# Reordering the starts and ends of the two attention stages of a two-layer attention and mixture-of-experts kernel

## The chip, the cores and the metric

The kernel runs on one core of a Trainium2 chip. TensorE (PE) multiplies matrices, VectorE (DVE), ScalarE (ACT) and GpSimd (POOL) work elementwise, SyncE (SP) issues most of the transfers; each engine follows its own list of instructions, and they meet at semaphores. The metric is the device time of one execution in microseconds (us).

## The reference

Sixteen sequences of 512 tokens, 128 wide, pass through attention, experts, attention, experts; each of the four adds the layer norm of its result, taken on layer-normed input, to `x`:

```python
x = x + _layernorm(_L0_attn_ref(_layernorm(x), ...))
x = x + _layernorm(_L0_ffn_ref(_layernorm(x), ...))
x = x + _layernorm(_L1_attn_ref(_layernorm(x), ...))
x = x + _layernorm(_L1_ffn_ref(_layernorm(x), ...))
```

Both attentions are causal with 16 heads of 8 numbers. Layer 0 takes keys and values from a latent of 32 after a gelu; layer 1 has plain projections and adds a bias that falls with the distance of the tokens. The first experts (8, hidden size 512, silu) take the two best of a softmax router for each token, behind a mixing matrix; the second (14, hidden size 256, gelu) also take the best two, with weights normed to one. All is float32.

## The kernel before

A sequence is a unit: four tiles of 128 tokens. Each layer runs attention over its 16 units, then a table of the experts' tiles, then the experts.

**A body.** `sweep` calls a body for n = -2 (layer 1: -3) to 18 on each engine, the middle ones in a hardware loop, with three buffers (`NB`) in turn. Body n has 16 slots. It computes the scores, exponentials and products with the values of unit n, the row maxima of unit n+1, the projections of unit n+2 and the routing of units n-2 and n-3. So the first unit is projected in body -2; in body -1 its maxima are taken while unit 1 is projected, slot by slot in turn; and only body 0 has scores.

**A projection.** DVE norms the unit (`xn`, L537) and PE projects it. To keep float32 accuracy in bfloat16 products, POOL and DVE split q and k into three bfloat16 parts: POOL casts the first (L653) and subtracts it (`rest`, L659), DVE casts the second (L582), POOL writes the third (L664). SP writes the parts to DRAM (`stack_dram`, L749), six transfers, and reads them back in another arrangement into `q_stack` and `k_stack` (L790, L791), four transfers of 512 KB. `stack_dram` exists once: SP writes the parts of unit n+2 only after the loads of unit n+1 have landed. Sixteen of its 64 rows, for q and for k, hold constants (the causal bias), copied in from two inputs (L801, L802) at the start of each layer.

**Zeros.** Half of `k_stack` must hold zeros, and `v_aug` zeros and a column of ones. DVE sets the one (L598, L599) and POOL the other (L675, L677), at slot 1 of body -2 in each layer, since the experts' weights use that memory in between.

**Maxima.** PE forms score groups in PSUM (`m_ps`, L213 and L218), DVE reduces each to row maxima (L493); halfway and at the end a maximum is split in parts, turned by PE, and loaded through DRAM.

**Routing and table.** POOL scatters every unit's rows into `sorted_in` (L1218), sorted by expert. After the last unit PE counts the experts' rows (L1523 to L1531) and DVE makes the table (L1540 to L1564). POOL sets a block of padding rows to zero with a row number in each (`table_gpsimd`, L1570, L1573, in the memory of `probs`) and writes one block of 128 rows behind each expert's rows by indirect transfers (L1578): 8 in layer 0, 14 in layer 1. Further spare rows of zeros are written by SP at the start of each layer (L795, L796). In layer 0 PE also folds a bias into the experts' (64 matmuls, L1781), ahead of the table. Then SP loads the experts' rows tile by tile (L1509), after all scatters, padding and spare rows have landed; PE turns them (L1379) and multiplies (L1387, L1397), with the weights that DVE copies for each tile (L1452).

**Start of layer 1.** Each unit first collects what layer 0's experts gave it: SP loads the rows (L1281, L1282), DVE sums them (L1237), and takes statistics for a layer norm, whose factor POOL computes (L1271, L1273), before DVE adds it to `x` (L1265). In a loop body this stands in slots 8 to 15.

Of the kernel before, what the change touches and what calls it, by code (L numbers as in the profile page):

```python
# [48 lines left out]
class Attention:  # L49
# [9 lines left out]
    def __init__(self, stack, ctx, nc, x_sb):  # L59
# [9 lines left out]
        self.k_stack = sb("k_stack", [P, NB, 2, PAIRS, T], BF16)  # L69

        self.v_aug = sb("v_aug", [P, NB, TT, H, 32])
        self.probs = sb("probs", [P, 4, 2, T])
        self.xn = sb("xn", [P, TT, C])
        self.xn_t = sb("xn_t", [P, T])
        self.gelu = sb("gelu", [64, T])
        self.part = sb("part", [P, 2, 3, T], BF16)
        self.full = sb("full", [P, 2, T])
        self.rest = sb("rest", [P, T])
        self.neg_max = sb("neg_max", [P, 2, TT, 8])
        self.max_rest = sb("max_rest", [P, TT, 8])  # L80
        self.max_part = sb("max_part", [P, 2, TT, 3, 8], BF16)
        self.max_t = sb("max_t", [24, 2, T], BF16)
        self.quad = sb("quad", [P, T])
# [6 lines left out]
        self.rstd = sb("rstd", [P, 2, TT])  # L90
        self.minus_mean = sb("minus_mean", [P, TILES])
        self.square_sum = sb("square_sum", [P, 2, TT])
# [37 lines left out]
def sweep(eng, body, first):  # L130
# [3 lines left out]
    for n in range(first, lo):  # L134
        body(n, n % NB)
# [3 lines left out]
    for n in range(hi, B + 3):  # L139
        body(n, n % NB)  # L140


def attention_tensor(pe, nc, A, W, R, Q=None):
# [6 lines left out]
    def body(n, turn):  # L150
# [3 lines left out]
        if has(n - 1) and (not isinstance(n, int) or n >= 1):  # L154
            free = (A.out_ready, TT * now - 1)
        elif n > 0:
            free = (R.less_ready, n - 2)
        else:
            free = (A.v_ready, now + 2) if n > -2 else None
# [141 lines left out]
        for slot in range(SLOTS):  # L301
            groups = schedule[slot] if has(n + 1) else []
# [30 lines left out]
            if slot == 2 and has(n + 2):  # L333
                free = project_x()
            if slot == 3 and has(n + 2) and layer == 0:
                free = project_latent()
            if slot == 4 and has(n + 2):
                free = project_q()
            if slot == 5 and has(n + 2):
# [8 lines left out]
            if slot == 9 and has(n + 1):  # L348
# [3 lines left out]
            if slot == 11 and has(n + 2):  # L352
# [11 lines left out]
def attention_scalar(act, nc, A, W, R, Q=None):  # L364
# [4 lines left out]
    def body(n, turn):  # L369
# [40 lines left out]
        for slot in range(SLOTS):  # L410
# [3 lines left out]
            if slot == 10 and has(n + 1):  # L414
# [6 lines left out]
            if slot == 12 and has(n + 2):  # L421
# [5 lines left out]
            if slot == 3 and has(n + 2):  # L427
# [5 lines left out]
            if slot == 4 and has(n + 2) and layer == 0:  # L433
                act.wait_ge(A.gelu_full, now + 3)
                do(A.gelu[:, :], W.misc[0:64, :], ACT.Gelu, bias=W.bkd[:, :]).then_inc(A.gelu_ready, 1)
            if slot == 5 and has(n + 2):
                take_whole(0, W.bq[:, :] if layer == 0 else None, A.q_full, A.q_ready)
            if slot == 6 and has(n + 2):
# [5 lines left out]
            if slot == 0 and has(n + 2) and layer == 1:  # L444
# [32 lines left out]
def attention_vector(dve, nc, A, W, R, Q=None):  # L477
# [5 lines left out]
    def body(n, turn):  # L483
# [66 lines left out]
        for slot in range(SLOTS):  # L550

            groups = schedule[slot] if has(n + 1) else []
# [10 lines left out]
            if slot == 0 and has(n + 2) and layer == 0:  # L563
# [1505 lines left out]
```

## Time and profile before

| | |
|---|---|
| time, median of three runs | 2603.86 us (2601.8 to 2605.97) |
| the profiled execution | 2605.13 us, its span 2603.3 us |
| mean granted TensorE clock | 0.922 |
| PE busy | 2084.4 us (80%) |
| DVE busy | 1755.1 us (67%) |
| ACT busy | 1457.4 us (56%) |
| POOL busy | 1089.6 us (42%) |
| instructions | 62821 |

Busy shares are means over stages that are not alike. In order of time there are: loading and folding of constants up to about 20 us, layer 0's attention up to about 1007 us, its table up to 1037 us, its experts up to 1304 us, then layer 1's attention up to about 2230 us, its routing and table up to 2296 us, its experts up to about 2510 us, and a last collection of the results. Between the sixteen units of a layer PE is nearly always busy; at the starts and ends it is not.

### The profile page before, as it was taken

The numbers are of one execution on the slowest core, as the hardware profiler recorded it, in microseconds if no ns is written. First come the engines' busy times: TensorE is split into PE (matmuls) and PEld (weight loads), VectorE is DVE, ScalarE is ACT, GpSimd is POOL, SyncE is SP. The second block draws the span as 40 slices with busy tenths as digits, with TensorE's granted clock in tenths as the row PEclk, the third lists the DMA queues.
The fourth block names the chain that finished last, engine by engine and source line by source line (L and its number), as shares of the span: only waits on it lengthen the run. The fifth ranks groups of instructions, "written<-read, shape, count | busy, mean of one in ns | idle before, by whom it ended". The sixth has DMA issues, their size and how long they took to land. (4 is left out here: it accounts for less than half of the span.)

```text
span 2603.3 us, 62821 instructions
## 1 busy us (share of the span) xinstructions
PE 2084.4 (80%) x17788; PEld 1336.3 (51%) x17788; DVE 1755.1 (67%) x5211; ACT 1457.4 (56%) x3386; POOL 1089.6 (42%) x1245
## 2 busy tenths in 40 slices
PE   2799999898999974999916999998989999269840
PEld 1355555455555543999903555555545554157730
DVE  3677777777777732555546788888888875345558
ACT  0366666666666651777702666665656666146644
POOL 1112434343434445777721213333333332556655
PEclk9899999999999985999956999999999999579975
DMA  6233223342223222222234343334333430323345
GB/s 153 59 91 89 73 72 88 86 106 78 73 72 88 67 75 61 66 69 68 63 83 108 83 115 102 88 110 112 109 89 97 122 87 24 109 76 88 87 134 175
DMA packets 212524, 233.93 MB, mean 90 GB/s; under 512 B 30572, under 2 KB 191916, under 8 KB 204012
## 3 DMA queue, kind: packets, MB, share of 16 engines
q1 hardware_dynamic: 192236, 193.55, 28.3%
q0 software_dynamic: 17792, 36.76, 4.5%
q8 instruction: 132, 2.16, 0.4%
q14 instruction: 124, 1.02, 0.1%
q10 hardware_dynamic: 2240, 0.44, 0.1%
HBM read 127.98 MB, written 103.72 MB: 89 GB/s over the span
## 5 line engine op out<-in xcount | busy, mean ns | idle before, releaser
L493 DVE TENSOR_REDUCE neg_max<-m_ps 128x1 f32<-128x384 f32 (+3 forms) x1408 | 863.3, 638 | 289.2 <-PE m_ps L218 279.5
L377 ACT ACTIVATE probs<-s_ps 128x1024 f32<-128x1024 f32 (+3 forms) x1024 | 693.9, 703 | 427.4 <-PE s_ps L180 413.8
L218 PE MATMUL m_ps<-k_stack,q_stack 128*128 128x128 bf16 (+3 forms) x2048 | 517.5, 308 | 0.0
L180 PE MATMUL s_ps<-q_stack,k_stack 128*128 128x512 bf16 (+3 forms) x2048 | 507.2, 303 | 0.0
L213 PE MATMUL m_ps<-causal_sb,ident_sb 128*128 128x128 bf16 (+2 forms) x1408 | 355.0, 252 | 141.6 <-DVE neg_max L493 83.0
L178 PE MATMUL s_ps<-ident_sb,causal_sb 128*128 128x128 bf16 x2048 | 411.4, 222 | 33.7 <-ACT probs L377 19.7
L196 PE MATMUL o_ps<-probs,v_aug 128*32 128x512 f32 (+3 forms) x4096 | 382.8, 446 | 0.1
L1486 POOL DMA_INDIRECT token_out<-x_out,x_ids x278 | 297.2, 1069 | 154.6 <-issue 89.8
L1218 POOL DMA_INDIRECT sorted_in<-route_rows,route_row x256 | 256.3, 1001 | 242.4 <-DVE route_row L1063 145.0
L1420 ACT ACTIVATE x_hidden<-s_ps,x_tile 128x128 f32<-128x128 f32 x828 | 242.8, 366 | 123.0 <-PE s_ps L1387 85.6
L213 PEld LDWEIGHTS m_ps<-causal_sb,ident_sb 128*128 128x128 bf16 x1408 | 138.1, 98 | 289.5 <-DVE neg_max L493 214.2
L178 PEld LDWEIGHTS s_ps<-ident_sb,causal_sb 128*128 128x128 bf16 x2048 | 197.5, 99 | 120.7 <-ACT probs L377 56.5
L180 PEld LDWEIGHTS s_ps<-q_stack,k_stack 128*128 128x128 bf16 x2048 | 201.4, 98 | 95.2 <-issue 12.5
L1387 PE MATMUL s_ps<-x_rows_t,x_tile 128*128 128x128 f32 x1656 | 246.3, 286 | 3.2 <-ACT x_hidden L1420 1.4
L218 PEld LDWEIGHTS m_ps<-k_stack,q_stack 128*128 128x128 bf16 x2048 | 194.7, 100 | 73.1 <-issue 8.8
L1397 PE MATMUL m_ps<-x_tile,x_hidden 128*128 128x128 f32 x1656 | 230.7, 275 | 0.2 <-DVE x_out L1462 0.2
L1387 PEld LDWEIGHTS s_ps<-x_rows_t,x_tile 128*128 128x128 f32 x1656 | 209.7, 194 | 20.4 <-issue 4.4
L1397 PEld LDWEIGHTS m_ps<-x_tile,x_hidden 128*128 128x128 f32 x1656 | 207.9, 193 | 0.4 <-issue 0.4
L664 POOL TENSOR_TENSOR part<-rest,part 128x512 bf16<-128x512 f32 x64 | 74.6, 1165 | 247.4 <-DVE part L582 247.4
L1460 DVE SCALAR_TENSOR_TENSOR x_ids<-x_rows,x_tile 128x1 uint32<-128x1 f32 x278 | 75.5, 271 | 131.6 <-PE m_ps L1397 126.5
L196 PEld LDWEIGHTS o_ps<-probs,v_aug 128*32 128x32 f32 x4096 | 81.4, 108 | 110.9 <-issue 59.6
L1452 DVE COPY x_tile<-x_weights 128x643 f32 (+1 forms) x139 | 87.8, 632 | 71.9 <-issue 71.1
(212 smaller groups left out, 2870.2 us busy)
## 6 DMA issues: line engine op xcount, KB each, us to landing
q_stack<-stack_dram SPq DMA_DIRECT2D x64, 512.0 KB
k_stack<-stack_dram SPq DMA_DIRECT2D x64, 512.0 KB
stack_dram<-part SPq DMA_DIRECT2D x64, 384.0 KB
x_rows<-sorted_in SPq DMA_DIRECT2D x278, 65.0 KB
stack_dram<-part SPq DMA_DIRECT2D x64, 256.0 KB
stack_dram<-part SPq DMA_DIRECT2D x64, 128.0 KB
route_shared<-token_out SPq DMA_DIRECT2D x16, 512.0 KB, 4.1
last_got_sb<-token_out SPq DMA_DIRECT2D x16, 512.0 KB, 4.0
```

What stands on the lines that cost most here:

```text
L178: mm(bank[:, 0:P], W.causal[:, :], W.ident16[:, :], start=True, stop=False, skip_group_check=True)
L180: last = mm(bank[:, 0:T - kt * P], A.k_stack[:, cur, half, pair, kt * P:(kt + 1) * P], A.q_stack[:, cur, pair, kt * P:T], start=False, sto ...
L196: last = mm(W.o_ps[32 * c:32 * c + 32, kt * P:T], A.v_aug[:, buf, kt, 4 * j + c, :], A.probs[:, g % 4, half, 0:T - kt * P], start=(kt == 0 ...
L213: mm(bank[:, :, keys - P:keys], W.ident16[:, :], W.causal[:, :].unsqueeze(1).to_broadcast([P, heads, P]), start=True, stop=False, skip_gro ...
L218: last = mm(bank[:, h - h0, :], A.q_stack[:, nxt, pair, qt * P:(qt + 1) * P], A.k_stack[:, nxt, half, pair, 0:keys], start=False, stop=(h ...
L377: do(A.probs[:, g % 4, :, 0:T - kt * P], W.s_ps[:, 2 * (g % 2):2 * (g % 2) + 2, 0:T - kt * P], ACT.Exp, scale=SCALE).then_inc(A.probs_read ...
L493: v.tensor_reduce(A.neg_max[:, ph, qt, h0:h0 + heads], W.m_ps[:, g % 2, 0:heads * (qt + 1) * P].rearrange("p (h k) -> p h k", h=heads), AX ...
L1218: pool.indirect_dma_start(W.sorted_in, bass.IndirectOffsetOnAxis(ap=R.row[:, turn, t, j:j + 1], axis=0), R.rows[:, turn, t, :], None).then ...
L1387: last = mm(W.s_ps[:, i, f * P:(f + 1) * P], X.tile[:, (k + 1) % 8, f * P:(f + 1) * P], X.rows_t[:, i, :], start=True, stop=True)
L1397: last = mm(W.m_ps[:, i, 0:C], X.hidden[:, (k - 1) % 4, f * P:(f + 1) * P], X.tile[:, (k - 1) % 8, F + f * C:F + (f + 1) * C], start=(f == ...
L1420: last = nc.scalar.activation(X.hidden[:, (k + 1) % 4, f * P:(f + 1) * P], W.s_ps[:, i, f * P:(f + 1) * P], func, bias=X.tile[:, (k + 1) % ...
L1486: pool.indirect_dma_start(W.token_out, bass.IndirectOffsetOnAxis(ap=X.ids[:, b:b + 1], axis=0), X.out[:, b, :], None).then_inc(X.out_writt ...
```

## The change

`k_stack` is zeroed once, by DVE's first two instructions of the program (`zero_keys`); `v_aug` by POOL's first two instructions, and in layer 1 again ahead of everything else of that layer (`set_values`). For that both arrays move to the end of the attention's memory, `k_stack` out of the experts' way.

Body -1 runs twice: first with its projections alone (`near=False`), then with its maxima and collections alone (`ahead=False`). `stack_dram` exists three times, so that writing the parts waits for loads two units further back. The constant rows are copied into each of the three: six copies of 256 KB at the start, and at the end of layer 0's attention three with layer 1's k rows; the wait for them moves to the first load of a stack. The spare rows of both layers are written at the end of layer 0's attention too. Units 0 and 1 of layer 1 are collected at slots 2 and 3.

The padding block is set in `v_aug`, at slot 0 of body 17, ahead of the last unit's scatters; its blocks are written by plain transfers whose row number the issuing engine loads into a register, half of them by SP, half by ACT. In layer 0 PE computes the table ahead of the fold.

```diff
     for n in range(first, lo):
-        body(n, n % NB)
+        if n == -1:
+            body(n, n % NB, near=False)
+            body(n, n % NB, ahead=False)
+        else:
+            body(n, n % NB)
...
+def collect_slots(n):
+    if isinstance(n, int) and n < -1:
+        return 2, 2, 2, 3, 3
+    return 8, 12, 13, 14, 15
...
-            if slot == 1 and isinstance(n, int) and n == -2:
-                v.memset(A.k_stack[64:P, :, 0, :, :].bitcast(F32), 0.0)
-                v.memset(A.k_stack[0:64, :, 1, :, :].bitcast(F32), 0.0).then_inc(A.rows_set, 1)
...
+            if slot == 0 and isinstance(n, int) and n == B + 1:
+                table_gpsimd(pool, nc, A, R, W)
...
-            if slot == 1 and isinstance(n, int) and n == -2:
-                g_.memset(A.v_aug[:, :, :, :, :], 0.0).then_inc(A.v_zeroed, 1)
...
-        if has(n + 2) and begun(LOADS * (now + 2)):
-            sp.wait_ge(A.stack_loaded, LOADS * (now + 2))
+        if ahead and has(n + 2) and begun(LOADS * now):
+            sp.wait_ge(A.stack_loaded, LOADS * now)
...
+                sp.wait_ge(A.rows_set, 1)
+                sp.wait_ge(A.rows_written, 16 * NB * (layer + 2))
...
-    sp.dma_start(W.stack_dram[0, ALIBI_ROW:64], W.q_rows).then_inc(A.rows_written, 16)
-    sp.dma_start(W.stack_dram[1, ALIBI_ROW:64], W.k_rows[layer]).then_inc(A.rows_written, 16)
-    sp.wait_ge(A.rows_written, 32 * (layer + 1))
...
+def stack_rows_sync(sp, A, W, layer):
+    for buf in range(NB):
+        if layer == 0:
+            sp.dma_start(W.stack_dram[buf, 0, ALIBI_ROW:64], W.q_rows).then_inc(A.rows_written, 16)
+        sp.dma_start(W.stack_dram[buf, 1, ALIBI_ROW:64], W.k_rows[layer]).then_inc(A.rows_written, 16)
...
-    for e in range(R.n):
-        pool.indirect_dma_start(W.sorted_in, bass.IndirectOffsetOnAxis(ap=R.pad_row[:, e:e + 1], axis=0),
-                                W.pads[:, e, :], None).then_inc(R.padded, 16)
+def table_pads(eng, nc, R, W, parity):
+    eng.wait_ge(W.pads_set, 2 * R.layer + 2)
+    eng.wait_ge(R.pad_ready, R.layer + 1)
+    for e in range(parity, R.n, 2):
+        row = eng.value_load(R.pad_row[0:1, e:e + 1], min_val=0, max_val=e * REGION + B * T)
+        eng.sem_inc(W.passed, 1)
+        eng.dma_start(W.sorted_in[bass.ds(row, P), :], padding_rows(R, W)[:, e, :]).then_inc(R.padded, 16)
...
+                    stack_rows_sync(sp, A, W, 1)
+                    for r in R:
+                        spare_rows_sync(sp, r, W)
+                table_pads(sp, nc, R[layer], W, 0)
...
+                table_tensor(pe, nc, R[layer], W)
                 if layer == 0:
                     fold_experts_tensor(pe, nc, R[0], X[0], W)
-                table_tensor(pe, nc, R[layer], W)
```

The order of instructions shows where the pieces went. First DVE in layer 0, before, from the norming of unit 0; `L527` begins unit 1's statistics.

```order
L537 TENSOR_SCALAR xn<-x_sb,minus_mean,rstd 128x128 x4
L598 MEMSET k_stack 64x3x2048
L599 MEMSET k_stack 64x3x2048
L582 CAST part<-rest 128x512 x2
L493 TENSOR_REDUCE neg_max<-m_ps 128x4 x2
L493 TENSOR_REDUCE neg_max<-m_ps 128x2
L527 BN_STATS stats<-x_sb 128x6 x4
```

The same stretch of DVE in the changed kernel.

```order
L553 TENSOR_SCALAR xn<-x_sb,minus_mean,rstd 128x128 x4
L598 CAST part<-rest 128x512 x2
L543 BN_STATS stats<-x_sb 128x6 x4
L548 BN_AGGR mean_var<-stats 128x2 x4
L586 TENSOR_SCALAR minus_mean<-mean_var 128x4
L553 TENSOR_SCALAR xn<-x_sb,minus_mean,rstd 128x128 x4
L598 CAST part<-rest 128x512 x2
L509 TENSOR_REDUCE neg_max<-m_ps 128x4 x2
```

The memsets are gone from between `xn` and the casts, and unit 1's norming and casts stand ahead of the first maximum.

Next SP from the last row load of layer 0's experts into layer 1, before (`in_q_rows` and `in_k_rows` are the constant rows, `kept_dram` and `token_out` what a unit collects).

```order
L1509 DMA x_rows<-sorted_in 128x130
L795 DMA sorted_in<-zeros_sb 128x14x128
L796 DMA sorted_in<-spare_sb 128x14x2
L801 DMA stack_dram<-in_q_rows 16x8192
L802 DMA stack_dram<-in_k_rows 16x8192
L1281 DMA route_shared<-kept_dram 128x4x128
L1282 DMA route_shared<-token_out 128x4x256
```

And now.

```order
L1545 DMA x_rows<-sorted_in 128x130
L1317 DMA route_shared<-kept_dram 128x4x128
L1318 DMA route_shared<-token_out 128x4x256
L1317 DMA route_shared<-kept_dram 128x4x128
L1318 DMA route_shared<-token_out 128x4x256
L777 DMA stack_dram<-part 128x3x512
```

The four transfers ahead of the first collection have left this place.

Last, POOL at the end of layer 1's attention, before: unit 14's last scatters, unit 15's factor and scatters, the padding.

```order
L1218 DMA sorted_in<-route_rows,route_row 118272x130 x7
L1082 TENSOR_SCALAR route_rstd<-route_square_sum 128x4
L1084 TENSOR_TENSOR route_rstd<-route_rstd,minus_half_sb 128x4
L1218 DMA sorted_in<-route_rows,route_row 118272x130 x16
L1570 MEMSET probs 128x1820
L1573 TENSOR_SCALAR probs<-numbers_sb,token_first_sb 128x14
L1578 DMA sorted_in<-probs,route_pad_row 118272x130 x14
```

And now.

```order
L1254 DMA sorted_in<-route_rows,route_row 118272x130 x7
L1613 MEMSET v_aug 128x1820
L1616 TENSOR_SCALAR v_aug<-numbers_sb,token_first_sb 128x14
L1118 TENSOR_SCALAR route_rstd<-route_square_sum 128x4
L1120 TENSOR_TENSOR route_rstd<-route_rstd,minus_half_sb 128x4
L1254 DMA sorted_in<-route_rows,route_row 118272x130 x16
L1522 DMA token_out<-x_out,x_ids 23552x128 x7
```

The memset and the row numbers stand ahead of unit 15's factor, and no padding transfer is left on POOL.

## Rows read from the trace of the kernel before

**Rows 1.** Windows: stretch, its length, busy (instructions) of PE, PEld, DVE, ACT, POOL, clock, DMA share, GB/s

```profile
62.00:101.00 39.00, 28.99 (x134) 11.69 (x134) 31.11 (x63) 5.19 (x8) 7.08 (x8) 0.82 0.27 72
107.00:112.00 5.00, 5.00 (x27) 2.87 (x26) 2.80 (x7) 1.66 (x3) 0.00 (x0) 0.50 0.00 0
112.00:120.00 8.00, 8.00 (x71) 4.10 (x69) 6.56 (x18) 5.06 (x8) 1.26 (x2) 0.95 0.03 8
200.00:300.00 100.00, 93.04 (x834) 52.13 (x833) 74.23 (x196) 65.55 (x139) 30.35 (x41) 1.00 0.27 70
1314.00:1316.00 2.00, 0.00 (x0) 0.00 (x0) 0.00 (x0) 0.00 (x0) 0.00 (x0) 0.50 1.93 133
1376.00:1418.00 42.00, 30.48 (x132) 13.21 (x132) 33.72 (x72) 4.26 (x6) 7.13 (x8) 0.66 0.40 102
```

**Rows 2.** Timeline, layer 0's start: start, duration, what ran [idle time before, what ended it]

```profile
13.40 0.28 DVE L1803 TENSOR_SCALAR token_first_sb<-partition_sb 128x1 f32<-128x1 f32 x3 [13.27 <-DMA columns_sb<-in_be]
21.98 5.79 DVE L537 TENSOR_SCALAR xn<-x_sb,minus_mean,rstd 128x128 f32<-128x128 f32 x4 [1.55 <-POOL rstd L646]
...
35.60 5.18 DVE L599 MEMSET k_stack<- 64x6144 f32 x1 [1.32 <-issue]
40.71 0.35 DVE L582 CAST part<-rest 128x512 bf16<-128x512 f32 x1
...
68.84 1.11 DVE L537 TENSOR_SCALAR xn<-x_sb,minus_mean,rstd 128x128 f32<-128x128 f32 x4
```

**Rows 3.** Timeline of POOL in the same stretch

```profile
21.89 5.23 POOL L675 MEMSET v_aug<- 128x6144 f32 x1
...
37.39 1.15 POOL L659 TENSOR_TENSOR rest<-full,part 128x512 f32<-128x512 f32 x1
```

**Rows 4.** Timeline of PE: the first maximum of unit 0, and of unit 1

```profile
62.07 0.61 PE L213 MATMUL m_ps<-causal_sb,ident_sb 128*128 128x512 bf16 x1 [20.39 <-DMA k_stack<-stack_dram]
...
106.82 0.61 PE L213 MATMUL m_ps<-causal_sb,ident_sb 128*128 128x512 bf16 x1 [5.93 <-DMA k_stack<-stack_dram]
```

**Rows 5.** Timeline of PE, layer 0's end

```profile
1003.75 13.79 PE L1781 MATMUL s_ps<-columns_sb,x_weights 128*128 128x1 f32 x64
...
1020.21 0.66 PE L1531 MATMUL misc<-route_marks,route_tiles 8*1 8x136 f32 x2
...
1037.42 0.85 PE L1387 MATMUL s_ps<-x_rows_t,x_tile 128*128 128x128 f32 x3
```

**Rows 6.** Timeline of DVE, then of SP, layer 0's end

```profile
1007.03 0.17 DVE L1066 TENSOR_TENSOR route_seen<-route_seen,route_new 128x8 bf16<-128x8 bf16 x1
...
1022.64 0.18 DVE L1791 TENSOR_TENSOR x_weights<-x_weights,s_ps 128x32 f32<-128x32 f32 x1
...
1026.20 0.77 DVE L1452 COPY x_tile<-x_weights 128x1157 f32 x1 [1.06 <-issue]
...
1034.06 1.50 SPq L1509 DMA_DIRECT2D x_rows<-sorted_in  x2
```

**Rows 7.** Timeline of SP, POOL and DVE, layer 1's start

```profile
1308.48 0.41 SPq L795 DMA_DIRECT2D sorted_in<-zeros_sb  x1
...
1320.87 0.39 SPq L1281 DMA_DIRECT2D route_shared<-kept_dram  x1
...
1347.39 1.15 POOL L659 TENSOR_TENSOR rest<-full,part 128x512 f32<-128x512 f32 x1
...
1354.81 0.35 DVE L582 CAST part<-rest 128x512 bf16<-128x512 f32 x1
```

**Rows 8.** Timeline of DVE, POOL and SP, layer 1's end

```profile
2262.25 0.24 DVE L1542 TENSOR_SCALAR route_pad_row<-route_rank,partition_sb 128x14 uint32<-128x14 f32 x1
...
2272.06 1.63 POOL L1570 MEMSET probs<- 128x1820 f32 x1
...
2291.12 0.96 POOL L1578 DMA_INDIRECT sorted_in<-probs,route_pad_row  x1 [0.30 <-issue]
2294.49 1.48 SPq L1509 DMA_DIRECT2D x_rows<-sorted_in  x2
```

More of the change, by code:

```diff
@@ L148, in attention_tensor, with body @@
     misc16 = W.misc[:, :].bitcast(BF16)
-    def body(n, turn):
+    def body(n, turn, ahead=True, near=True):
         now = n + first
@@ L347, in body @@
                 free = finish_y()
-            if slot == 9 and has(n + 1):
+            if slot == 9 and near and has(n + 1):
                 free = max_turned(0, now + 1)
@@ L351, in body @@
                 pe.wait_ge(A.v_set, layer + 1)
-            if slot == 11 and has(n + 2):
+            if slot == 11 and ahead and has(n + 2):
                 free = project_v()
@@ L367, in attention_scalar, with body @@
     first = layer * B
-    def body(n, turn):
+    def body(n, turn, ahead=True, near=True):
         now = n + first
@@ L443, in body @@
                 exps(slot, 0)
-            if slot == 0 and has(n + 2) and layer == 1:
+            if slot == 0 and ahead and has(n + 2) and layer == 1:
                 W.wait_for_x(act, layer, n + 2)
@@ L481, in attention_vector, with body @@
     schedule = max_schedule()
-    def body(n, turn):
+    def body(n, turn, ahead=True, near=True):
         now = n + first
@@ L562, in body @@
                 take_heads(3, now - 1)
-            if slot == 0 and has(n + 2) and layer == 0:
+            if slot == 0 and ahead and has(n + 2) and layer == 0:
                 W.wait_for_x(dve, layer, n + 2)
@@ L630, in attention_gpsimd, with body @@
     first = layer * B
-    def body(n, turn):
+    def body(n, turn, ahead=True, near=True):
         now = n + first
@@ L694, in body @@
                 rest(1)
-            if slot == 9 and has(n + 2):
+            if slot == 9 and ahead and has(n + 2):
                 last_part(1)
@@ L706, in body @@
                 scatter(pool, nc, R, W, n - 3, cur, TOP * TT - 1)
-            if slot == 13 and has(n + 3) and layer == 1:
+            if layer == 1 and near and has(n + 3) and slot == collect_slots(n)[2]:
                 collect_rstd(pool, nc, Q, W, n + 3)
@@ L716, in attention_sync, with body @@
     wide = PAIRS * T
-    def body(n, turn):
+    def body(n, turn, ahead=True, near=True):
         now = n + first
@@ L755, in body @@
             load_weights(sp, nc, R, X, W)
-        if has(n + 3) and layer == 1:
+        if near and has(n + 3) and layer == 1:
             collect_load(sp, Q, W, n + 3)
```

135 lines of the change are left out of this document (78 added, 57 removed).

## The prediction

> **What bounds the kernel now.** I read the windows first. In the loop, between 200 and 300 us, PE is busy 93.04 of 100 us at full clock [rows 1]: that part is bound by PE, and no instruction is taken from it, so I expect nothing there. The stages before and behind the loop are different. From 62 to 101 us PE is busy 28.99 of 39 us and DVE 31.11, and in layer 1 from 1376 to 1418 us 30.48 and 33.72 of 42 [rows 1]. There a chain of dependent steps sets the time, and what leaves the chain leaves the total. So I read four stages in the timelines, engine by engine, each time asking which wait ended last: layer 0's start [rows 2 to 4], its end [rows 5, 6], layer 1's start [rows 7] and its end [rows 8]. All times are of the profiled execution, 2605.13 us, which stands 1.27 above the median of 2603.86.
>
> **Layer 0's start.** Three things go from the chain.
> First, `xn` of unit 0 takes 5.79 us at 21.98, and the same four instructions take 1.11 at 68.84 [rows 2]. What differs is POOL's memset of `v_aug`, 5.23 us from 21.89 [rows 3]: DVE got nearly nothing done until it ended. With the memset at the program's start, 5.79 - 1.11 = 4.68 us go.
> Second, the cast of q's second part starts at 40.71, when the second memset of `k_stack` ends (35.60 + 5.18 = 40.78), though POOL's `rest` was ready at 37.39 + 1.15 = 38.54 [rows 2, 3]. That is 2.17.
> Third, from unit 0's first maximum (62.07) to unit 1's (106.82) are 44.75 us, the last 5.93 of them a wait for unit 1's `k_stack` [rows 4]. In the new order unit 1 is projected while unit 0's parts go through DRAM, where PE before was idle for 20.39 us [rows 4]. What stays is the reductions: DVE's 31.11 us less unit 1's `xn` (1.11) and two casts (0.35 each) are 29.3. With no more idle time than a first maximum's start (under 1 us) the stage takes 30.3. If all of DVE's idle time in the window, 39 - 31.11 = 7.89, stays, it takes about 37.2. I take 32.5, nearer the first, since the projection's waits, which made the gaps, leave with it: a gain of 12.25, within 7.5 and 14.5.
>
> Against that stand three costs. The two memsets on DVE now come first, each 5.18 + 1.32 = 6.50 us, 13.0 together, and DVE before waited until 13.27 for constants anyway [rows 2]; that cover is just enough, and I charge 0.3. But POOL's memset now runs beside them, and `xn` lost 4.68 us beside it; if the memsets lose as much, they end near 17.7 and all behind them is 4.4 later. `rest` (1.15) inside the second memset shows no harm, so I stay at 0.3.
> The six row copies, 1.5 MB, are issued by SP behind the load of `x` and ahead of unit 0's parts. At the 133 GB/s of a row copy in layer 1 [rows 1] they take about 12 us. If they begin near 27 (an estimate: twice the 13.27 us that the constants take, since `x` is loaded between), they end at 39; the parts, which the casts before finished from 41 on, will be ready from 41 - 7 = 34 on, and only the copies not yet done hold them. If the copies ran at half that rate they would end near 51, and hold back all by up to 12.7. And unit 1's second cast may be ready a little after unit 0's first maximum, with the reductions queued behind it on DVE. For both together I charge 1.0.
> Sum: 4.68 + 2.17 + 12.25 - 0.3 - 1.0 = **17.8** us gained, with bounds from a loss of 3 (all costs at their worst) to a gain of 21.
> On this step the Trainium skill, "DMA: Bandwidth & Descriptors", section "Queues, rings and completion order", speaks against the change: the descriptors of one queue are consumed in the order of its rings on each DMA engine, so the parts could not overtake the copies. No row here shows the two side by side; by that rule alone it would be rival B.
>
> **Layer 0's end.** Now the fold, 13.79 us from 1003.75, runs ahead of the table, whose last matmuls end at 1020.21 + 0.66 = 1020.87 [rows 5]; the first load of rows waits for the padding until 1034.06 and the experts' first product is at 1037.42 [rows 5, 6]. The table needs only the counts of unit 15, at 1007.03 + 0.17 [rows 6]. POOL's padding memset stands ahead of unit 15's factor now and delays these by about 1.5 (0.93 for 8/14 of layer 1's 1.63 [rows 8], as estimate 0.6 for the small operation). From fold to table end are 1020.87 - 1017.54 = 3.33. So the table ends near 1007.2 + 1.5 + 3.33 = 1012.0, the fold near 1025.8, and the scaling and the first copy of weights 1026.97 - 1022.64 = 4.33 later [rows 6], at 1030.1; I leave 0.9 for the product's own start. The padding, four transfers each on SP and ACT from 1010 on, is no longer last; the fold is. First product near 1031.0: **6.4** gained, within 4 and 8.
>
> **Layer 1's start.** SP issues the first collection at 1320.87, after four transfers that begin at 1308.48 [rows 7]; these are gone, and issued at the end of layer 0's attention, under PE's fold. 12.39. The memset of `v_aug` moves away from `xn` as in layer 0: 4.68. The cast starts at 1354.81, and `rest` ended at 1347.39 + 1.15 = 1348.54 [rows 7]: 6.27. The new costs are POOL's memset, now beside the sums of unit 0's collection, and unit 1's collection, now on DVE between `xn` and the cast: I charge 1.5 for both; they could be 6 if the whole memset fell on the sums. The maxima stage, 42 us with DVE busy 33.72 [rows 1], loses `xn` and the casts (1.8) and, as I choose, 2.5 of its 8.28 us of idle time; less than in layer 0, for unit 2's collection stays in it. 4.3, within 1.8 and 10.
> Sum: 12.39 + 4.68 + 6.27 - 1.5 + 4.3 = **26.1**, within 20 and 32.
>
> **Layer 1's end.** The load of the rows is issued at 2294.49, 2.41 behind the last of 14 padding transfers on POOL, 2291.12 + 0.96 [rows 8]. POOL's scatters end where its memset starts, 2272.06. With the padding off POOL, the load follows the last scatter: 2272.06 + 2 (memset and small operation, now ahead of the scatters) + 2.41 = 2276.5. The padding itself starts at the pad rows, 2262.25 + 0.24 + 2, and takes seven transfers per engine. Two row loads with their registers take SP 1.48 [rows 8], so 0.74 each is one bound; 2.4 each, about one landing, the other: 2269.7 to 2281.3, plus landing. Up to 1.4 each the scatters decide. 2294.49 - 2276.5 = 18.0; I take **17.5**, within 10 and 20.
>
> **Sum.** 17.8 + 6.4 + 26.1 + 17.5 = 67.8; 2605.13 - 67.8 = 2537.3, and less 1.27 **2536 us** as median. Behind these stages the loop and the experts start earlier and are as long as before. That the gain isn't given back in the loop rests on the first paragraph: its period is PE's, not that of anything which started late.
>
> **Rivals.**
> *B: the row copies hold the parts back.* For it: they are the only big transfers ahead of the parts, on one issuing engine. Against it: before, the two copies stood there as well and the parts were not late. Layer 0's start would gain 7 instead of 17.8: 2547.
> *C: a lower clock as the stages get denser or shift.* Right behind the stall before unit 1's maximum the clock was 0.50 (1.2 GHz) for 5 us with PE busy all the time, and 0.95 in the 8 us after it [rows 1]. If unit 0's body stays at 1.2 GHz for 10 us longer in both layers, it loses about 9.3 each (93.04% busy [rows 1], twice as long), 18.6 in all: 2555. Against it: the new order has fewer stalls of PE, and the stage at 0.66 mean clock shows no more DVE idle time (8.28 of 42) than that at 0.82 (7.89 of 39) [rows 1], so the maxima hardly feel the clock. The Trainium skill, "TensorE: Matmul & The Clock Gate", Part 1 "The HAM clock gate", says that the throttled clock is the default and activity releases it; the two rows agree.
> *D: padding by SP and ACT is slow,* at 2.4 us or more each. Only layer 1's end feels it, by 7: 2543. For it: each address goes through a register and the instruction waits for its value.
> *E, slower:* the clock stays at 1.2 GHz through whole units at the start of both layers. From unit 1's first maximum at 106.82 to the fold at 1003.75 [rows 4, 5] stand 17 bodies of 52.8 us, of which 93% are PE, so one at half clock costs about 49. The gain of 67.8 is used up by 1.4 such units; two of them, one in each layer, make 2536 + 98 = 2634. What would have to happen is that maxima without projections between them keep PE under what releases the clock, and that body 0 doesn't either; the row at 0.95 after 5 us speaks against it.
> *F, no change:* what starts earlier waits for something that doesn't move. In layer 0 that would be the landing of `x`, but the chain between 22 and 107 us shows waits on the chip's own steps alone.
>
> **How the numbers follow.** Forecast 0.62, B 0.17, C 0.12, D 0.04, E 0.03, F 0.02. The first's own range is 2525 to 2546, from terms partly at their bounds. With B, C and D the range is 2522 to 2560. A measurement of this kernel tells about 0.2% (5 us) from no change. Forecast, B, C and D are faster, 0.95; F is the same, 0.02; E is slower, 0.03.
>
> **What would show it.** Right: `xn` of unit 0 near 1.1 us in both layers; its q cast right behind `rest`; unit 0's first maximum near 56 us and unit 1's 32 behind it, with no long wait for `k_stack`; layer 0's experts' first product 6 us earlier behind its last unit; the first collection of layer 1 straight behind the experts' last output; the row load within 3 us of the last scatter at layer 1's end. Wrong in B: the parts' writes landing late, PE waiting for the first `k_stack` until after 60. Wrong in C or E: granted clock at 0.50 deep in body 0. Wrong in D: the row load released by padding, not by a scatter. Most would be off if DVE's first memsets ran longer than 13 us.

## The result and the profile after

The changed kernel takes 2536.75 us (median of four runs, 2535.24 to 2537.97) against 2603.64 for the kernel before: a ratio of 0.9738 with an interval of 0.9726 to 0.9751. The forecast was 2536, and the profiled execution lost 69.9 us where the sum of terms had 67.8. That agreement hides terms that were too small (unit 1's maxima, layer 1's start) and terms that were too large (both layers' ends), as the stages show. Each is the time between two events that both kernels have: the first maximum of unit 0 and of unit 1 in each layer (PE), the first product of layer 0's experts (PE), SP's first transfer behind them, and the first row load of layer 1's experts (SP).

| stage, in the profiled execution | before | after | gain | forecast |
|---|---|---|---|---|
| start to unit 0's first maximum | 62.07 | 57.07 | 5.0 | 5.55 |
| to unit 1's first maximum | 44.75 | 28.44 | 16.3 | 12.25 |
| to the experts' first product | 930.60 | 927.79 | 2.8 | 6.4 |
| to SP's first transfer behind the experts | 271.06 | 271.21 | -0.15 | 0 |
| to unit 1's first maximum, layer 1 | 110.68 | 82.68 | 28.0 | 26.1 |
| to layer 1's first row load | 875.33 | 859.28 | 16.05 | 17.5 |
| to the end of the span | 308.81 | 306.93 | 1.9 | 0 |

These are single executions. In the second profiled execution of the changed kernel (the last run below) the stage to unit 1's first maximum gains 14.1 and the one to the experts' first product 5.1. The last stage took 305.8 to 310.1 us in the runs below, so its 1.9 us can't be told from what differs between executions.

The timeline of the changed kernel at layer 0's start: `xn`, unit 0's first cast and unit 1's `xn` on DVE, then POOL, SP (the parts' writes and the first load of a stack) and PE's first maxima of units 0 and 1. They answer to [rows 2 to 4].

```profile
2.10 5.18 DVE L646 MEMSET k_stack<- 64x6144 f32 x1 [1.97 <-issue]
8.60 5.18 DVE L647 MEMSET k_stack<- 64x6144 f32 x1 [1.32 <-issue]
14.18 0.28 DVE L1851 TENSOR_SCALAR token_first_sb<-partition_sb 128x1 f32<-128x1 f32 x3 [0.40 <-DMA columns_sb<-in_be]
22.76 1.11 DVE L553 TENSOR_SCALAR xn<-x_sb,minus_mean,rstd 128x128 f32<-128x128 f32 x4 [1.55 <-POOL rstd L677]
34.68 0.43 DVE L598 CAST part<-rest 128x512 bf16<-128x512 f32 x1 [10.81 <-POOL rest L690]
41.47 1.11 DVE L553 TENSOR_SCALAR xn<-x_sb,minus_mean,rstd 128x128 f32<-128x128 f32 x4 [1.38 <-POOL rstd L677]
...
0.75 5.22 POOL L653 MEMSET v_aug<- 128x6144 f32 x1 [0.29 <-POOLq L2122]
...
36.42 5.04 SPq L777 DMA_DIRECT2D stack_dram<-part  x6
44.48 0.49 SPq L820 DMA_DIRECT2D q_stack<-stack_dram  x1
...
57.07 0.61 PE L229 MATMUL m_ps<-causal_sb,ident_sb 128*128 128x512 bf16 x1 [1.99 <-DMA k_stack<-stack_dram]
...
85.51 0.38 PE L229 MATMUL m_ps<-causal_sb,ident_sb 128*128 128x512 bf16 x1
```

`xn` is down to 1.11 us and the cast follows `rest`. DVE's first memset, beside POOL's, took 5.18 us like the second one, which runs alone: those two don't slow each other. Unit 1's first maximum waits for nothing.

Next the windows (columns as in [rows 1]): the maxima stage and the first stretch of unit 0's body.

```profile
57.00:85.00 28.00, 21.33 (x111) 7.64 (x114) 26.02 (x47) 1.87 (x2) 0.32 (x1) 1.00 0.48 118
...
92.00:100.00 8.00, 7.95 (x75) 4.14 (x73) 5.30 (x13) 5.70 (x9) 0.00 (x0) 1.00 0.01 2
```

DVE is busy 26.02 of 28 us: the stage is now bound by the reductions. The clock stays at 1.00 (2.4 GHz) into unit 0's body, where before it was 0.50 (1.2 GHz) for 5 us [rows 1].

Layer 0's end in the changed kernel: POOL scatters unit 14 (the second scatter, then the last), DVE waits to reuse the buffer of row numbers, and PE runs the fold and the first product. They answer to [rows 5, 6].

```profile
977.53 1.08 POOL L1254 DMA_INDIRECT sorted_in<-route_rows,route_row  x1 [3.40 <-issue]
985.22 0.96 POOL L1254 DMA_INDIRECT sorted_in<-route_rows,route_row  x1 [0.30 <-issue]
...
990.76 0.17 DVE L1097 COPY route_rows<-token_sb 128x4 f32<-128x4 f32 x1 [7.70 <-DMA sorted_in<-route_rows,route_row]
...
994.38 13.81 PE L1829 MATMUL s_ps<-columns_sb,x_weights 128*128 128x1 f32 x64
...
1013.30 2.05 PE L1423 MATMUL s_ps<-x_rows_t,x_tile 128*128 128x128 f32 x8 [4.58 <-DVE x_rows_t L1483]
```

The new waits are POOL's 3.40 us and DVE's 7.70 for the scatters to land. (Unit 14's scatters are the eight from 970.55 on; the seven that the order of instructions shows ahead of unit 15's factor are unit 13's.) In the kernel before the same two waits were 0.77 and 1.87 us:

```profile
996.50 1.08 POOL L1218 DMA_INDIRECT sorted_in<-route_rows,route_row  x1 [0.77 <-issue]
...
1006.57 0.17 DVE L1061 COPY route_rows<-token_sb 128x4 f32<-128x4 f32 x1 [1.87 <-DMA sorted_in<-route_rows,route_row]
```

What runs beside them in the changed kernel is on SP:

```profile
969.47 1.81 SPq L841 DMA_DIRECT2D stack_dram<-in_k_rows  x3
971.32 0.58 SPq L831 DMA_DIRECT2D sorted_in<-zeros_sb  x1
971.95 0.61 SPq L832 DMA_DIRECT2D sorted_in<-spare_sb  x1
972.60 2.62 SPq L831 DMA_DIRECT2D sorted_in<-zeros_sb  x1
975.25 2.85 SPq L832 DMA_DIRECT2D sorted_in<-spare_sb  x1
```

These are layer 1's constant rows and the spare rows of both layers, which the change put here. The last of the spare rows landed 14.4 us behind its issue, at 989.6.

Last, layer 1's start and end (SP, DVE and PE; then the padding on SP and ACT, the last scatter and the row load), against [rows 7, 8].

```profile
1284.51 0.39 SPq L1317 DMA_DIRECT2D route_shared<-kept_dram  x1
...
1299.47 1.12 DVE L553 TENSOR_SCALAR xn<-x_sb,minus_mean,rstd 128x128 f32<-128x128 f32 x4 [3.33 <-POOL rstd L677]
...
1305.88 2.36 DVE L965 TENSOR_SCALAR route_shared<-route_shared,route_got_mean_var,route_got_rstd 128x128 f32<-128x128 f32 x4 [1.58 <-POOL route_got_rstd L1309]
...
1308.89 0.42 DVE L598 CAST part<-rest 128x512 bf16<-128x512 f32 x1
...
1350.13 1.14 DVE L1273 SCALAR_TENSOR_TENSOR route_shared<-route_shared,weight 128x128 f32<-128x128 f32 x4 [1.90 <-DMA route_shared<-token_out]
...
1351.93 0.28 PE L229 MATMUL m_ps<-causal_sb,ident_sb 128*128 128x256 bf16 x1 [3.14 <-DVE neg_max L509]
...
2214.14 7.58 SPq L1627 DMA_DIRECT2D sorted_in<-v_aug  x7
2213.89 6.92 ACTq L1627 DMA_DIRECT2D sorted_in<-v_aug  x7
2221.66 0.96 POOL L1254 DMA_INDIRECT sorted_in<-route_rows,route_row  x1 [0.30 <-issue]
2226.47 8.28 SPq L1545 DMA_DIRECT2D x_rows<-sorted_in  x8
```

The first collection starts at once. `xn` took 5.78 us in the kernel before, beside POOL's memset there:

```profile
1336.09 5.78 DVE L537 TENSOR_SCALAR xn<-x_sb,minus_mean,rstd 128x128 f32<-128x128 f32 x4 [3.33 <-POOL rstd L646]
```

Unit 1's collection now stands ahead of unit 0's cast on DVE, and unit 2's, whose load was queued behind unit 1's stack loads, makes DVE wait 1.90 us in the middle of the maxima. Padding costs about 1 us a block on each of two engines.

### The profile page after: what moved, and what is told of

Read it like the earlier page. It is cut to its first block and busy times, and to the rows that moved or that the text cites. A ratio compares the mean times of both kernels' runs of the same rounds, so it can differ in the third digit from the quotient of the medians.

```text
span 2533.4 us, 62753 instructions
## 1 busy us (share of the span) xinstructions
PE 2073.4 (82%) x17604; PEld 1333.0 (53%) x17788; DVE 1733.2 (68%) x5209; ACT 1458.5 (58%) x3386; POOL 1066.7 (42%) x1223
## 3 DMA queue, kind: packets, MB, share of 16 engines
q14 instruction: 125, 1.02, 0.1%
## 5 line engine op out<-in xcount | busy, mean ns | idle before, releaser
L234 PE MATMUL m_ps<-k_stack,q_stack 128*128 128x128 bf16 (+3 forms) x1984 | 488.7, 302 | 0.0
L196 PE MATMUL s_ps<-q_stack,k_stack 128*128 128x384 bf16 (+3 forms) x1928 | 471.8, 296 | 0.0
L1423 PEld LDWEIGHTS s_ps<-x_rows_t,x_tile 128*128 128x128 f32 x1656 | 209.5, 194 | 26.1 <-DVE x_tile L1488 6.9
L1465 ACT ACTIVATE x_tile<-x_weights 128x643 f32 (+1 forms) x139 | 104.0, 748 | 68.2 <-issue 34.7
```

What stands on the lines that cost most here:

```text
L196: last = mm(bank[:, 0:T - kt * P], A.k_stack[:, cur, half, pair, kt * P:(kt + 1) * P], A.q_stack[:, cur, pair, kt * P:T], start=False, sto ...
L234: last = mm(bank[:, h - h0, :], A.q_stack[:, nxt, pair, qt * P:(qt + 1) * P], A.k_stack[:, nxt, half, pair, 0:keys], start=False, stop=(h ...
L1423: last = mm(W.s_ps[:, i, f * P:(f + 1) * P], X.tile[:, (k + 1) % 8, f * P:(f + 1) * P], X.rows_t[:, i, :], start=True, stop=True)
```

## The experiments

All are edits of the changed kernel. On the chips that ran them the kernel before took 2598.7 to 2601.3 us, so ratios to it are compared; the changed kernel run again (the last run below) had 0.9731, interval 0.9718 to 0.9745, median 2530.04.

**Spare rows earlier.** The theory after the result was that SP's rows at layer 0's end delay the last scatters.

```diff
-                    for r in R:
-                        spare_rows_sync(sp, r, W)
+        if layer == 0 and isinstance(n, int) and n == 3:   # end of SP's body 3
+            for r in routes:
+                spare_rows_sync(sp, r, W)
```

> The changed kernel, with the spare rows of both layers (1.4 MB) written by SP behind body 3 of layer 0 instead of at the end of layer 0's attention. Theory: these rows, issued at 971 to 978 us, fill the DMA engines while POOL scatters unit 14; POOL's second scatter then waits 3.40 us and the last one lands 4.6 us after its issue, where before it was 0.77 and 1.4; moved, layer 0's end is 4 to 5.7 us shorter, 2531 to 2533 us in all. Rival: the two waits come from the padding memset that now stands ahead of unit 15's factor; then nothing changes, 2536 to 2538.

Ratio 0.9722 (0.9709 to 0.9735), 2528.34 us. POOL's wait fell to 2.46 us and DVE's to 3.54: part of the way back.

**Constant rows behind the experts' loads as well.**

```diff
                 experts_sync(sp, nc, R[layer], X[layer], W)
+                if layer == 0:
+                    stack_rows_sync(sp, A, W, 1)
```

> As the first, and layer 1's three constant k rows (0.75 MB) too leave the end of the attention: SP issues them behind the last row load of layer 0's experts. Theory: the rest of the 5.7 us goes, 2530 to 2532; the first collection of layer 1 is not held up, since the copies end before the experts' last output. Rival 1: 0.75 MB alone hold nothing up, and this is as the first within 1 us. Rival 2: the copies stand in the ring ahead of the collection and hold it for up to 4 us.

Ratio 0.971 (0.9697 to 0.9724), 2526.85 us. POOL's and DVE's rows of this kernel:

```profile
973.50 1.08 POOL L1257 DMA_INDIRECT sorted_in<-route_rows,route_row  x1 [0.77 <-issue]
...
983.58 0.17 DVE L1100 COPY route_rows<-token_sb 128x4 f32<-128x4 f32 x1 [1.87 <-DMA sorted_in<-route_rows,route_row]
```

Both waits are back to the very values of the kernel before, with the memset still ahead of unit 15's factor; so that the memset makes them is refuted, and so is rival 1, that 0.75 MB alone hold nothing up. Rival 2 is refuted too: the first collection of layer 1 is issued 271.26 us behind the experts' first product (changed kernel: 271.2), and unit 0's first maximum there follows 46.3 us later (46.0). By time alone this run isn't told from the one before it. In every execution with the spare rows at the layer's end (nine of them, two of the changed kernel itself) DVE's wait was 4.5 to 7.7 us; with the constant rows alone 3.54; with none 1.87 to 1.93. The collision costs 2.7 to 5.8 us.

**One pass.**

```diff
-        if n == -1:
-            body(n, n % NB, near=False)
-            body(n, n % NB, ahead=False)
-        else:
-            body(n, n % NB)
+        body(n, n % NB)
```

> The changed kernel with body -1 in one pass as before, all else kept. Theory: the two passes gave 16.3 us at layer 0's start, 6.2 in layer 1 and 1.7 by the clock in body 0, so 2558 to 2562. Rival: with three copies of the stack in DRAM unit 1's parts need not wait for unit 0's loads, so the stall of 5.9 us before unit 1's first maximum goes in one pass as well; then the passes are worth 16 to 18 only, 2552 to 2555.

Ratio 0.9808 (0.9794 to 0.9821), 2551.47 us: 18 to 20 us slower than the changed kernel, between the two expectations and nearer the rival's. The stall before unit 1's first maximum was 2.44 us instead of 5.93 [rows 4], shorter, as the rival says, but not gone. But the stage from unit 0's first maximum to unit 1's was 44.4 us, as long as before; in layer 1 it was 42.06 against 36.64. A window of this kernel shows why:

```profile
56.00:100.00 44.00, 32.66 (x132) 13.05 (x134) 32.11 (x67) 6.15 (x8) 7.08 (x8) 0.69 0.33 85
```

DVE is idle 12 of 44 us and the clock is at 0.69: with most of the stall gone the same steps still wait for each other in turn. The two passes are worth it for the interleaving, not for the stall.

**Zeros late.**

```diff
-            zero_keys(dve, nc, A)          # DVE, program start
+            if slot == 1 and isinstance(n, int) and n == -2 and layer == 0:
+                zero_keys(dve, nc, A)
-            set_values(pool, nc, A, 0)     # POOL, and layer 1's likewise
+            if slot == 1 and isinstance(n, int) and n == -2:
+                set_values(pool, nc, A, layer)
```

> The changed kernel with the memsets of k_stack (layer 0 only) and v_aug (both layers) back at slot 1 of body -2, all else kept. Theory: xn loses 4.7 us in each layer, and the casts of layer 0 wait for DVE's second memset again, 2.2, less 0.8 since constants are no longer waited for behind the memsets: 6 in layer 0 and 4.7 in layer 1, 2546 to 2548. Rival: with unit 1's projection ahead of the maxima the slack in unit 0's way through DRAM takes some of it: 2540 to 2543.

Ratio 0.9774 (0.9761 to 0.9788), 2543.37 us: 9 to 11 us slower, near the theory's 10.7: unit 0's first maximum comes 6.6 us later in layer 0, and 4.4 us later behind the first collection in layer 1. The rows show its mechanism again, DVE's first and POOL's second:

```profile
22.89 5.79 DVE L553 TENSOR_SCALAR xn<-x_sb,minus_mean,rstd 128x128 f32<-128x128 f32 x4 [1.55 <-POOL rstd L679]
...
22.80 5.23 POOL L655 MEMSET v_aug<- 128x6144 f32 x1
```

`xn` is 5.79 again, in layer 1 as well. It starts at 22.89, no earlier than with the memsets first (22.76): the 0.8 us by which the changed kernel's `xn` starts later than before are not the memsets' doing. Their cause is open.

**One copy of the stack.**

```diff
-                rows = W.stack_dram[new, which, ...]     # and the loads, the row copies
+                rows = W.stack_dram[0, which, ...]
-            sp.wait_ge(A.stack_loaded, LOADS * now)
+            sp.wait_ge(A.stack_loaded, LOADS * (now + 2))
```

> The changed kernel with one copy of the stack in DRAM instead of three: two constant row copies at the start instead of six, one k row copy at layer 0's end instead of three, and unit n+2's parts again written only after unit n+1's loads have landed. Theory: in two passes unit 1's parts are ready at 57 us, when unit 0's loads have just landed, and unit 1's stack is read from 85 us on only, so one copy costs nothing; the parts of unit 0 go out up to 1 us earlier and the last scatters lose one of their neighbours: 0 to 3 us faster than the changed kernel, ratio 0.9726 to 0.974. Rival: in the loop or in layer 1, where the loads are slower, the parts now wait, 2 us or more slower, ratio 0.9746 or more.

Ratio 0.9742 (0.9726 to 0.9758), 2532.95 us: no difference that can be told from the changed kernel, so neither expectation is settled by the time. SP's rows:

```profile
14.16 8.33 SPq L840 DMA_DIRECT2D stack_dram<-in_q_rows  x1
22.53 0.59 SPq L841 DMA_DIRECT2D stack_dram<-in_k_rows  x1
36.42 5.04 SPq L777 DMA_DIRECT2D stack_dram<-part  x6
44.49 0.49 SPq L820 DMA_DIRECT2D q_stack<-stack_dram  x1
```

With two row copies instead of six the parts' writes take from 36.42 to the first load at 44.49, and with six from 36.42 to 44.48: the copies cost the parts nothing. A price of one copy shows in layer 1, whose maxima stage was 38.3 us against 36.6 to 37.2 in the others that kept this stage: unit 1's parts wait for unit 0's loads there, unit 2's collection is queued behind them, and DVE waits 4.45 us for it instead of 1.90.

**Unit 2's collection ahead of unit 1's parts.**

```diff
-        if near and has(n + 3) and layer == 1:
+        if (ahead if isinstance(n, int) and n == -1 else near) and has(n + 3) and layer == 1:
             collect_load(sp, Q, W, n + 3)
```

> The changed kernel with unit 2's collection in layer 1 loaded ahead of unit 1's parts instead of behind unit 1's stack loads. Theory: the load then lands before the maxima and DVE's wait of 1.90 us and PE's of 3.14 in layer 1's maxima stage go: the stage 36.6 becomes 34 to 35, the total 1.5 to 3 us less. Rival: DVE sums the same rows in the same place and only the idle time moves, nothing gained; or the load, 768 KB, holds back unit 1's parts, which have slack.

Ratio 0.9724 (0.9708 to 0.974), 2527.99 us, not clear of the changed kernel by time alone. The trace is clear: the stage takes 34.02 us, 2.6 less than in the changed kernel, and DVE's sum waits for no load:

```profile
1345.43 1.13 DVE L1273 SCALAR_TENSOR_TENSOR route_shared<-route_shared,weight 128x128 f32<-128x128 f32 x4
```

**Padding by POOL again.**

```diff
-        eng.dma_start(W.sorted_in[bass.ds(row, P), :], padding_rows(R, W)[:, e, :]).then_inc(R.padded, 16)
+        eng.indirect_dma_start(W.sorted_in, bass.IndirectOffsetOnAxis(ap=R.pad_row[:, e:e + 1], axis=0),
+                               padding_rows(R, W)[:, e, :], None).then_inc(R.padded, 16)   # POOL, all of them
```

> The changed kernel with the padding blocks written by POOL's indirect transfers behind the last scatters, in both layers, as before. Theory: layer 1's row load is 16 to 18 us later again (14 transfers of 1.26 less what the plain ones cost), layer 0's first product 1 to 4 us later, since eight transfers end at 1012 and their landing and the load reach beyond the fold: 17 to 21 us slower, 2549 to 2553 on this chip's scale of 2532, ratio 0.980 to 0.982. Rival: the register loads on SP and ACT cost nearly as much, under 10 us.

Ratio 0.9832 (0.9816 to 0.9848), 2555.8 us: about 25 us slower, more than expected. From the pad rows to layer 1's row load are 30.1 us instead of 13.65, 16.4 more as forecast; but in layer 0 the first product comes 28.0 us behind unit 15's counts instead of 22.1, 6 more and not 1 to 4, since the rows then land only at 1015, after the fold (the other 2 to 3 us are not placed):

```profile
1015.20 0.45 PE L1415 MATMUL o_ps<-ident_sb,x_rows 128*128 128x128 f32 x1 [9.71 <-DMA x_rows<-sorted_in]
```

**Fold first.**

```diff
-                table_tensor(pe, nc, R[layer], W)
                 if layer == 0:
                     fold_experts_tensor(pe, nc, R[0], X[0], W)
+                table_tensor(pe, nc, R[layer], W)
```

> The changed kernel with the fold ahead of the table in layer 0, as before. Theory: the fold, 13.8 us, starts at 982 us and runs while PE otherwise waits 9.1 us for unit 15's counts, so the table is 4.6 us later but the fold 12 us earlier; the rows' load then waits for table and padding, to about 1007, and the first product is at 1010 to 1012 instead of 1013.3: 1 to 3 us faster, so that this part of the change gave nothing. Rival, the prediction's: the table first is worth 3 us or more, and this is as much slower.

Ratio 0.9729 (0.9713 to 0.9746), 2529.26 us. From unit 15's counts to the first product are 20.0 us instead of 22.1:

```profile
980.64 13.79 PE L1829 MATMUL s_ps<-columns_sb,x_weights 128*128 128x1 f32 x64
994.36 0.17 PE L1559 MATMUL misc<-ones_sb,route_seen 128*8 128x1 bf16 x1
```

The fold runs in PE's wait for the counts. The table is later, and with it the padding and the rows, for which PE waits until 1005.70; but fold, scaling and weights are ready before that. The prediction's reading fails for the kernel as it is: with the padding off POOL and the counts this late, the table ahead of the fold gave nothing, and costs 2 us. It need not fail without the collision: with both groups of rows moved, PE waited 3.33 us for the counts instead of 9.12 and the first product was at 1006.12; this run's 26.5 us from the rank matmuls just ahead of the fold (980.51) to the first product, counted from the same matmuls there (980.62), would give 1007.1, so there the table first would be worth about 1 us (an estimate; the pair was not run).

**Memset later.**

```diff
-            if slot == 0 and isinstance(n, int) and n == B + 1:
+            if slot == 8 and isinstance(n, int) and n == B + 1:
                 table_gpsimd(pool, nc, A, R, W)
```

> The changed kernel with POOL's padding memset and row numbers at slot 8 of body 17 instead of slot 0. Theory: at slot 0 they delay unit 15's factor by 1.55 us in layer 0 and 2.2 in layer 1, and with it the last scatters; at slot 8 POOL waits for 6 us anyhow, so both go: 3 to 4 us faster than the changed kernel, ratio 0.9722 to 0.9727, and from POOL's last projection to unit 15's first scatter wait the way is shorter by these amounts. Rival: the last scatters wait for the landing of earlier ones, and only the idle time moves: no change.

Ratio 0.9727 (0.9712 to 0.9742), 2528.32 us, against 0.9731 for the changed kernel beside it: nothing that can be measured. In layer 0 unit 15 was turned 1.6 us earlier (POOL waits 4.48 us for it instead of 6.10), but DVE then waits 5.56 for the scatters to land: while the collision lasts, the rival holds in layer 0. In the run below, without the collision, the way from unit 13's first scatter (body 16's first on POOL) to the counts is 39.4 us against 40.8 without this edit (constant rows behind), so there it gives 1.4. In layer 1 the way from unit 13's first scatter to the last one is 45.15 us against 46.29: 1.1 of the 2.2 expected.

**All that helped**, with the fold in two pieces:

```diff
+                if layer == 0:
+                    fold_experts_tensor(pe, nc, R[0], X[0], W, range(3))
                 table_tensor(pe, nc, R[layer], W)
                 if layer == 0:
-                    fold_experts_tensor(pe, nc, R[0], X[0], W)
+                    fold_experts_tensor(pe, nc, R[0], X[0], W, range(3, R[0].n))
```

> All that helped, together: spare rows at body 3, layer 1's k rows behind the experts' loads, unit 2's collection loaded ahead of unit 1's parts, the padding memset at slot 8, and the fold in two pieces, three experts (24 of 64 matmuls) ahead of the table, in PE's wait of 5 us for unit 15's counts, and five behind it. Expected from the single runs: 6 + 2.6 + 3.7 + 4 = 16 us less than the changed kernel, ratio 0.967 to 0.969. Rival: the pieces share one chain at layer 0's end, where the rows' load (last scatter and landing) is next behind the fold, so 10 to 12 us only, 0.9695 to 0.970.

Ratio 0.9689 (0.9676 to 0.9702), 2518.07 us: 12 us less than the changed kernel's 2530.04 beside it, the rival's size. (The ratio lies in the theory's range, which was counted from 0.9738; beside it the changed kernel had 0.9731.) It beats both kernels. From the counts to the first product are 18.6 us; next is DVE, which is still scaling and copying weights:

```profile
979.75 5.26 PE L1832 MATMUL s_ps<-columns_sb,x_weights 128*128 128x1 f32 x24
...
987.88 8.69 PE L1832 MATMUL s_ps<-columns_sb,x_weights 128*128 128x1 f32 x40
...
1001.68 2.04 PE L1426 MATMUL s_ps<-x_rows_t,x_tile 128*128 128x128 f32 x8 [2.46 <-DVE x_rows_t L1486]
```

**The changed kernel again**, beside the last two:

> The changed kernel itself, beside the other two for scale: ratio 0.9738 as before, within 0.0015; its waits at layer 0's end (3.40 and 7.70 us) and in layer 1's maxima (3.14) again there, within 1.5 us, if they belong to the kernel and not to one execution.

The ratio is 0.9731; POOL's wait 3.13 and PE's 3.60 (in layer 1's maxima) are there again within the bound, DVE's 4.54 is not (7.70 in the first execution). How much the collision costs differs between executions; that it is there does not.

Layer 0's maxima differ as well: from unit 0's first maximum to unit 1's are 30.67 us here and 28.44 in the first execution. The runs that leave this stage alone fall into the same two groups, 28.2 to 28.5 (seven runs) and 30.7 (unit 2's collection first, memset later). The matmuls of the scores show the difference, in the first execution and then in this one:

```profile
66.16 0.33 PE L234 MATMUL m_ps<-k_stack,q_stack 128*128 128x384 bf16 x1
```

```profile
66.55 0.53 PE L234 MATMUL m_ps<-k_stack,q_stack 128*128 128x384 bf16 x1
```

The longer form lasts until 76 us here and until 62 us there. The granted clock reads 1.00 from 57 to 76 us in both, so the rows don't say why.

## Why the prediction was right, and where its terms were off

**Layer 0's start: right in each mechanism, the gain in the maxima under-sized.** `xn` and the cast gave 6.0 us (40.71 to 34.68), as summed, less 0.8 that the zeros late show not to be the memsets'. The row copies, for which 1.0 was charged together with unit 1's second cast and on which rival B rested, cost nothing (one copy: 8.07 us from the parts to the loads, six: 8.06). They had all landed by 29.8 us, not by 39 as estimated, and the parts are written from 36.4 on; so the Trainium skill's rule on the order in a ring ("DMA: Bandwidth & Descriptors", "Queues, rings and completion order": descriptors are consumed in ring order, though a later one may finish its write before an earlier one) did not come to bear. A cost of the charged size was there all the same: from the parts to the loads the kernel before took 7.20 us, one pass with six copies 7.33, and every kernel with two passes 8.05 to 8.07, so 0.7 us come with the two passes; the mechanism is open. The stage of the maxima took 28.4 us, in the second execution 30.7, where 32.5 was chosen and 30.3 was the lower bound. The bound took from DVE's 31.11 us only unit 1's `xn` and casts. It left in unit 1's statistics (`L527` and what follows, 1.4 us) and two casts of the row maxima that took 1.02 and 0.59 us there and 0.18 in the changed kernel. The reductions themselves are as long as before (0.69 us for 512 columns in both).

**The clock went the other way than rivals C and E.** Behind the stall it was 0.50 in unit 0's body; with the stall gone it stays at 1.00 through 92 to 100 us. The Trainium skill's account ("TensorE: Matmul & The Clock Gate", Part 1 "The HAM clock gate"), that the lower clock is the default and activity lifts it, agrees with these two rows; the forecast had used it only against the change. What the clock gave back can't be told. Of the 2.8 us by which the stage to the experts' first product is shorter, 1.1 lie behind POOL's first scatter of unit 13 and 1.7 ahead of it, in bodies that the change doesn't touch. But that stretch took 859.15 us here, 859.98 in the second execution, 857.7 to 859.4 in the other runs, and 858.22 in one pass, where the clock begins it at 0.50 (0.65 in its third and fourth us): 1.7 us are within what differs between executions.

**Layer 0's end: wrong, at the step that costed the moved transfers at nothing.** The prediction put the four transfers of layer 1's start "under PE's fold". They are issued at 969 to 978 us, well ahead of the fold at 994, while POOL scatters unit 14, and the last unit's counts wait for those scatters to free their buffer. The prediction asked where the transfers left, and not what waits where they arrive. The two runs that move them away show the cause: the collision cost 5.8 us here, and with both groups of rows moved the stage is 921.3 us, 9.3 less than before, where the sum had 6.4. The second step, the table ahead of the fold, costs 2 us for the same reason: with the counts late the fold could have filled the wait. What the stage did gain came from the padding on SP and ACT, 6 us by its undoing.

**Layer 1's start: right, 28.0 for 26.1.** Of it 12.4 is the collection, 4.7 `xn` (5.78 to 1.12), 4.6 the cast (6.3 forecast; unit 1's collection on DVE ahead of it took the rest, with one step at 2.36 us beside POOL's operations where it takes 1.12 alone), and 6.2 the maxima (4.3 forecast).

**Layer 1's end: right, 16.05 for 17.5, though its last wait is the padding's.** The padding costs 1.0 to 1.1 us a block, under the 1.4 up to which the scatters were to decide, and the memset and row numbers ahead of the scatters cost 2.4 us where 2 was charged (unit 13's first scatter to the last: 46.29, before 43.84). Between the end of the last scatter's issue and the row load are 3.85 us and not 2.41; in the other executions with this padding 2.6 to 3.0. The forecast let the last scatter release the load, and left the padding's landing out of its comparison. The last padding transfer landed at 2225.5, 4.1 us behind its issue and 1.0 us ahead of the load; in every run with plain padding it is 1.0 to 1.1 us. The last scatter's landing is not in the trace; layer 0's last one landed 2.3 us behind its issue, and by that (an estimate) layer 1's would have been in at 2224.0. So the sign that was named for rival D is there, without D's price of 7: at most 1.5 us by these landings.

**The three DRAM copies** are worth nothing in two passes that the time shows, and 1 to 2 us of layer 1's maxima by the trace. In one pass the stall was 2.44 us with them, but the stage was no shorter for it.

## What to carry to other kernels

A transfer that is moved off one chain must be costed where it lands: look at which waits for landings stand there until it has landed itself (here 14 us), and on which engine the reuse of a buffer hangs. An engine's idle wait is room for work that was costed as a step of its own: the fold in pieces, the memset in a later slot, a load one stage earlier. And where two engines alternate in small steps, taking one side's work out of the stage can give more than any single wait in it shows: one stall of 5.93 us stood in a stage that lost 14 to 16.

## What was not expected of the hardware

POOL's indirect scatters were held up at their issue (0.77 to 3.40 us, and 5.24 in one run) and landed late while SP's plain transfers, among them 8-byte rows, were in flight on another queue, and the delay went with the transfers: here queues apart did not keep transfers apart. Whether their bytes or their number of small rows did it was not tried. A DVE operation with a tensor input lost 4.7 us beside POOL's memset, while DVE's own memset beside it lost nothing (5.18 us beside it and alone). The Trainium skill, "SBUF — State Buffer", "Who interferes with whom", says that a `tensor_scalar` can run in a two-port mode, that then the one of DVE and POOL that issues first keeps the ports which they share and the other is blocked, and that an instruction with at most one input, outside such modes, stays clear. POOL's memset began 0.09 us ahead of `xn` [rows 2, 3], which agrees; that `xn` runs in such a mode no row shows.
